# Expert rows merged on POOL, shared products in one bank, maxima taken negated, products of the identity in the waits of PE

## The edit

- `weigh`: after the fetch POOL multiplies all 16 fetched tiles of a group by their weights (one operation on 128x2048 elements) and adds them in two halvings (128x1024, then 128x512). DVE then adds one 128x512 sum to `h1` where it did 16 operations of 128x128. The weights are copied per group to `wk_now`.
- The products of both shared experts are summed in one bank, so `add_shared` is one operation; it stands after the first `choose` of step 0 of the next pass, not at the end of the pass.
- `attn_top` writes the negated maximum in one instruction; the scale is multiplied into the query's gain and offset once.
- `stay_busy` issues products of the identity with itself into a bank that is overwritten next: 12 in `attn_in`, 8 in `attn_turn`, 6 in every second `attn_turn_probs`, 6 in one `turn_chosen`, ahead of the wait; in two of these the order of waits is changed for it.

```diff
@@ -1075,7 +1076,6 @@
         qk_n = sb("qk_n", [P, 2, QT, P])
         q_t = sb("q_t", [P, W4])
         k_t = sb("k_t", [P, 2, W4])
-        top = sb("top", [P, 2, 4])
         ntop = sb("ntop", [P, 2, 4])
         z = sb("z", [P, QT, H1])
         rz = sb("rz", [P, QT, H1])
@@ -1270,14 +1270,15 @@
 
             def fetch(j, pair):
 
-                wait_apart(pool, cst, sm["merged"], j * TOP)
+                wait_apart(pool, cst, sm["merged"], j)
+                pool.wait_ge(sm["wk_step"], ONE + 3 * TOP)
+                nc.gpsimd.tensor_copy(wk_now[:, :, :], wk[:, ds(j * QT, QT), :]).then_inc(sm["idx_got"], 1)
                 nc.gpsimd.tensor_copy(idx_back[:, :].rearrange("p (t k) -> p t k", k=TOP),
                                       idx[:, ds(j * QT, QT), :]).then_inc(sm["idx_got"], 1)
-                wait_apart(pool, cst, sm["idx_got"], j + 1)
+                wait_apart(pool, cst, sm["idx_got"], j * 2 + 2)
                 for i in range(RING):
                     wait_apart(pool, cst, y_stored[i], (pair + 1) * (16 * 2 * (BS // RING)))
 
-                pool.wait_ge(sm["wk_done"], ONE + TOP)
                 for t in range(QT):
                     for c in range(TOP):
                         nc.gpsimd.indirect_dma_start(
@@ -1285,8 +1286,22 @@
                             in_offset=bass.IndirectOffsetOnAxis(ap=idx_back[:, t * TOP + c:t * TOP + c + 1], axis=0),
                         ).then_inc(sm["got"], 16)
 
+            def weigh(j):
+
+                wait_rows(pool, cst, sm["got"], j + 1)
+                nc.gpsimd.tensor_tensor(yg[:, :, :, :], yg[:, :, :, :],
+                                        wk_now[:, :, :].unsqueeze(3).broadcast_to([P, QT, TOP, P]),
+                                        ALU.mult).then_inc(sm["weighed"], 1)
+                wait_apart(pool, cst, sm["weighed"], j * 3 + 1)
+                for i, (to, of) in enumerate(((slice(0, 2), slice(2, 4)), (slice(0, 1), slice(1, 2)))):
+                    if i:
+                        wait_apart(pool, cst, sm["weighed"], j * 3 + 2)
+                    nc.gpsimd.tensor_tensor(yg[:, :, to, :], yg[:, :, to, :], yg[:, :, of, :],
+                                            ALU.add).then_inc(sm["weighed"], 1)
+
             def one_group(j, pair, more):
                 fetch(j, pair)
+                weigh(j)
                 n = [0]
 
                 def done(ins):
@@ -1346,8 +1361,8 @@
 
                 pe.wait_ge(block_in[s % RING], landed(k, s))
                 pe.wait_ge(sm["x_turned"], ONE + k * BS + s)
-                if s in (1, 2) and after_first(k):
-                    pe.wait_ge(sm["y_added"], ONE + k * SH - 2 + s)
+                if s == 2 and after_first(k):
+                    pe.wait_ge(sm["y_added"], ONE + k)
                 if s >= 3:
                     pe.wait_ge(sm["y_out"], ONE + k * BS + s - 2)
                 elif s == 0 and after_first(k):
@@ -1383,8 +1398,8 @@
 
                         if s >= 2:
                             pe.wait_ge(sm["y_out"], ONE + k * BS + s - 1)
-                        elif after_first(k):
-                            pe.wait_ge(sm["y_added"], ONE + k * SH - 1 + s)
+                        elif s == 1 and after_first(k):
+                            pe.wait_ge(sm["y_added"], ONE + k)
                     pe.wait_ge(sm["hid_done"], ONE + k * HD + 2 * s + half + 1)
                     e = pe.value_load(owner_of(k, s, half), min_val=SH, max_val=E + SH - 1)
                     for c in range(FC):
@@ -1394,30 +1409,35 @@
                     if half == 1:
                         last.then_inc(sm["y_ready"], 1)
                     return
-                j = s - BS
+                if s < S - 1:
+                    return
                 if half == 0:
-                    pe.wait_ge(sm["hid_done"], ONE + k * HD + NB + (j + 1) * FC)
-
-                    pe.wait_ge(sm["y_out"], ONE + k * BS + BS - 1 + j)
-                    if j == 0:
-                        pe.wait_ge(sm["x_turned"], ONE + k * BS + BS)
-                        pe.wait_ge(sm["ct_in"], ONE + 16 * k + 16)
-                        if not after_first(k):
-                            pe.wait_ge(sm["c_in"], ONE + 16 * 12)
+                    pe.wait_ge(sm["hid_done"], ONE + k * HD + HD)
+
+                    pe.wait_ge(sm["y_out"], ONE + k * BS + BS)
+                    pe.wait_ge(sm["ct_in"], ONE + 16 * k + 16)
+                    if not after_first(k):
+                        pe.wait_ge(sm["c_in"], ONE + 16 * 12)
                 for t in (2 * half, 2 * half + 1):
-                    if j == 0:
-                        mm(ps_y[s % 2][:, col(t)], ct[:, col(t)], b2[:, :], start=True, stop=False)
-                    for c in range(FC):
-                        last = mm(ps_y[s % 2][:, col(t)], hid[:, s % 2, c, col(t)], w2[:, j, c, :],
-                                  start=(j > 0 and c == 0), stop=(c == FC - 1))
+                    mm(ps_y[1][:, col(t)], ct[:, col(t)], b2[:, :], start=True, stop=False)
+                    for j in range(SH):
+                        for c in range(FC):
+                            last = mm(ps_y[1][:, col(t)], hid[:, j, c, col(t)], w2[:, j, c, :],
+                                      start=False, stop=(j == SH - 1 and c == FC - 1))
                 if half == 1:
-                    last.then_inc(sm["y_ready"], 1)
+                    last.then_inc(sm["y_ready"], SH)
+
+            def stay_busy(bank, n):
+
+                for _ in range(n):
+                    mm(bank[:, 0:P], ident[:, :], ident[:, :], start=True, stop=True)
 
             def attn_in(a):
 
                 pe.wait_ge(sm["f_acted"], ONE + a * QT)
                 if not isinstance(a, int) or a >= 2:
                     pe.wait_ge(sm["f_oacted"], ONE + (a - 1) * QT)
+                stay_busy(x0, 12)
                 pe.wait_ge(sm["a_silu"], ONE + a + 1)
                 for t in range(QT):
                     last = tr(x0[:, col(t)], sx[:, t, :], ident[:, :])
@@ -1432,6 +1452,8 @@
                        start=True, stop=True).then_inc(sm["a_qkv"], 1)
 
             def attn_turn(a):
+                pe.wait_ge(sm["a_bias"], ONE + a * QT + QT)
+                stay_busy(x0, 8)
                 pe.wait_ge(sm["a_norm"], ONE + a + 1)
                 for i, x in enumerate((x0, x1)):
                     for t in range(QT):
@@ -1451,9 +1473,10 @@
                 last.then_inc(sm["a_s"], 1)
 
             def attn_turn_probs(a, u):
+                pe.wait_ge(sm["a_ptc"], ONE + a * 8 + u)
+                if u % 2 == 0:
+                    stay_busy(x2, 6)
                 pe.wait_ge(sm["a_exp"], ONE + a * 8 + u + 1)
-
-                pe.wait_ge(sm["a_ptc"], ONE + a * 8 + u)
                 for c in range(4):
                     last = tr(x2[:, col(c)], p_s[:, u % 2, c, :], ident[:, :])
                 last.then_inc(sm["a_pt"], 1)
@@ -1503,8 +1526,10 @@
             def turn_chosen(f, i, t, chunks):
 
                 n = i * QT + t
+                pe.wait_ge(sm["f_ctc"], ONE + f * (3 * QT) + n)
+                if i == 0 and t == 2:
+                    stay_busy(x2, 6)
                 pe.wait_ge(sm["chosen_done"], ONE + f * (3 * QT) + n + 1)
-                pe.wait_ge(sm["f_ctc"], ONE + f * (3 * QT) + n)
                 for c in range(chunks):
                     last = tr(x2[:, col(c)], chosen[:, t % 2, col(c)], ident[:, :])
                 last.then_inc(sm["f_ct"], 1)
@@ -1692,7 +1717,7 @@
                 act.wait_ge(sm["a_ntop"], ONE + a * 8 + u + 1)
                 for c, (t, b, h) in enumerate(unit(u)[1]):
                     last = nc.scalar.activation(p_s[:, u % 2, c, :], (x0, x1)[u % 2][:, c * P:(c + 1) * P],
-                                                ACT.Exp, bias=ntop[:, u % 2, c:c + 1], scale=SCALE,
+                                                ACT.Exp, bias=ntop[:, u % 2, c:c + 1],
                                                 accum_out=z[:, t, h:h + 1])
                 last.then_inc(sm["a_exp"], 1)
 
@@ -1860,25 +1885,15 @@
             tile = lambda j, t: h1[:, ds(j * QT + t, 1), :].rearrange("p a n -> p (a n)")
             group = lambda j: h1[:, ds(j * QT, QT), :]
 
-            def add_shared(k, j):
-                v.wait_ge(sm["y_ready"], ONE + k * S + BS + j + 1)
-                v.wait_ge(sm["y_added"], ONE + k * SH + j)
-                tt(group(k), four(ps_y[j]), group(k), ALU.add).then_inc(sm["y_added"], 1)
-
-            def add_experts(a):
-
-                v.wait_ge(sm["y_added"], ONE + a * SH + SH)
-                wait_rows(v, cst, sm["got"], a + 1)
-                for c in range(TOP):
-                    if c:
-                        v.wait_ge(sm["merged"], ONE + a * TOP + c)
-                    for t in range(QT):
-                        last = stt(out=tile(a, t), in0=yg[:, t, c, :], scalar=wk[:, ds(a * QT + t, 1), c],
-                                   in1=tile(a, t), op0=ALU.mult, op1=ALU.add)
```

(35 more changed lines are left out.)

## The computation

```python
def _L0_ffn_ref(...):
    gate_probs = softmax(x @ gate_w.T)
    top_v, top_i = top_k(gate_probs, 4)
    top_v = softmax(top_v)
    combine = einsum('tk,tke->te', top_v, one_hot(top_i, 16))
    for e in range(16):
        routed = routed + combine[:, e:e + 1] * _mlp(x, re_w1[e], re_b1[e], re_w2[e], re_b2[e])
    for j in range(2):
        shared = shared + _mlp(x, se_w1[j], se_b1[j], se_w2[j], se_b2[j])
    return routed + shared / 2
def _L1_attn_ref(x, ...):          # 8 heads of 16, N = 1024
    xn = _ln(x); q, k, v = silu(xn) @ w_q + b_q, ...
    q = _ln(q, g_q, be_q) * 128 ** -0.5; k = _ln(k, g_k, be_k)
    w = softmax(einsum('bhid,bhjd->bhij', qh, kh))
    return silu(w @ vh) @ w_o + b_o
def _L1_ffn_ref(x, ...):
    acts = gelu(x @ ip.T); keep the 64 largest of 512
    process = gelu(kept @ piw.T); softmax of the 128 largest of 256, times process_values
    output = gelu(agg @ oiw.T); keep the 64 largest of 512, times output_patterns
h = h + _L0_ffn_ref(_layernorm(h)); h = h + _L1_attn_ref(_layernorm(h)); h = h + _L1_ffn_ref(h)
```

## Baseline

| | before |
|---|---|
| median of 3 runs | 4126.38 us |
| profiled execution, its own time | 4133.24 us |
| its span | 4131.5 us |
| PE / PE weight load busy | 3133.9 / 2582.1 us |
| DVE busy | 3158.6 us |
| ACT busy | 1898.7 us |
| POOL busy | 846.0 us |
| granted TensorE clock, mean | 0.817 |

### Its profile

The page is one execution under the profiler, slowest core; times in us unless marked ns, Lnnn a source line. Parts: engine busy times, 40 slices in busy tenths (PEclk is TensorE's granted clock), DMA queues, the critical chain, the costliest instruction groups (busy, mean ns, idle before and its releaser), DMA issues. The chain is left out here.

```text
span 4131.5 us, 77351 instructions
## 1 busy us (share of the span) xinstructions
PE 3133.9 (76%) x19594; PEld 2582.1 (62%) x19595; DVE 3158.6 (76%) x9366; ACT 1898.7 (46%) x5622; POOL 846.0 (20%) x1110
## 2 busy tenths in 40 slices
PE   1199999965397887887979788797888978767643
PEld 0178878863386676766767667677666767655422
DVE  5287786625101688889898898888989888899999
ACT  2174474422255554554554545455454545533311
POOL 7311111110612312213121230312303012021000
PEclk9999999977697977879787797887879788775555
DMA  2623233272452322213222232222313222100000
GB/s 88 222 74 131 83 116 127 88 235 90 141 156 76 94 58 80 81 54 95 61 76 66 69 89 57 81 65 73 89 46 88 57 68 74 44 20 11 3 3 3
DMA packets 247603, 333.80 MB, mean 81 GB/s; under 512 B 29227, under 2 KB 138047, under 8 KB 244799
## 3 DMA queue, kind: packets, MB, share of 16 engines
q1 hardware_dynamic: 222927, 264.97, 21.6%
q0 software_dynamic: 19264, 55.62, 4.2%
q10 hardware_dynamic: 5040, 8.98, 0.6%
HBM read 249.17 MB, written 92.87 MB: 83 GB/s over the span
## 5 line engine op out<-in xcount | busy, mean ns | idle before, releaser
L1966 DVE MATCH_REPLACE8 tow_work<-tow_best,tow_work 128x256 f32<-128x256 f32 (+1 forms) x1856 | 983.5, 537 | 0.0
L1960 DVE MAX8 tow_best<-tow_work 128x8 f32<-128x256 f32 (+1 forms) x1856 | 927.6, 541 | 12.9 <-issue 12.9
L1678 ACT ACTIVATE tow_hid<-tow_ps_h,tow_w1r 128x128 f32<-128x128 f32 x1536 | 422.6, 380 | 303.2 <-PE tow_ps_h L1367 290.6
L1367 PE MATMUL tow_ps_h<-tow_xs,tow_w1r 128*128 128x128 f32 x3072 | 482.4, 323 | 32.1 <-ACT tow_xs L1661 24.2
L1367 PEld LDWEIGHTS tow_ps_h<-tow_xs,tow_w1r 128*128 128x128 f32 x3072 | 452.7, 233 | 77.5 <-issue 44.3
L1391 PE MATMUL tow_ps_y<-w,tow_hid 128*128 x3072 | 407.0, 285 | 3.7 <-issue 1.2
L1391 PEld LDWEIGHTS tow_ps_y<-w,tow_hid 128*128 128x128 f32 x3072 | 382.8, 199 | 30.6 <-issue 24.6
L1283 POOL DMA_INDIRECT tow_yg<-scr_ys,tow_idx_back x256 | 251.7, 983 | 326.1 <-DMA scr_ys<-tow_ys 242.1
L1779 ACT COPY tow_ch_t<-tow_ps_x 128x512 f32<-128x512 f32 (+1 forms) x192 | 99.6, 519 | 443.0 <-PE tow_ps_x L1509 440.7
L1323 POOL TENSOR_SCALAR tow_pool_tmp<-tow_mv 128x4 f32<-128x4 f32 x16 | 3.6, 227 | 1449.5 <-DVE tow_mv L1937 1449.5
L1267 POOL DMA_INDIRECT scr_xs<-tow_xd,tow_idx_out x256 | 254.5, 994 | 88.6 <-issue 76.7
(11 more groups left out here) (244 smaller groups left out, 6292.5 us busy)
## 6 DMA issues: line engine op xcount, KB each, us to landing
tow_w1r<-in_w1b SPq DMA_DIRECT2D x384, 258.0 KB
att_rel_v<-in_pv SPq DMA_DIRECT2D x128, 256.0 KB, 2.9
tow_xr<-scr_xs SPq DMA_DIRECT2D x192, 128.0 KB
scr_ys<-tow_ys SPq DMA_DIRECT2D x192, 128.0 KB, 2.7
att_xg<-scr_xt SPq DMA_DIRECT2D x64, 256.0 KB, 2.6
scr_o<-att_o_t SPq DMA_DIRECT2D x16, 1024.0 KB, 4.9
mix_og<-scr_o SPq DMA_DIRECT2D x16, 1024.0 KB, 6.5
scr_xs<-in_wt POOLq DMA_DIRECT2D x8, 768.0 KB, 11.5
```

Of the source, the lines that this page charges most:

```text
L1367: last = mm(ps_h[n % 2][:, col(c)], w1r[:, s % RING, b, col(c)], xs[:, s % 2, col(b)], start=True, stop=True)
L1678: last = nc.scalar.activation(hid[:, s % 2, c, b * P:(b + 1) * P], ps_h[n % 2][:, c * P:(c + 1) * P], ACT.Gelu, bias=w1r[:, s % RING, b, F ...
L1960: nc.vector.max(best[:, b, :], src[b]).then_inc(sm["found"], 1)
L1966: nc.vector.match_replace(work[:, b, 0:width], best[:, b, :], src[b], GONE).then_inc(sm["cleared"], 1)
```

## Expected

It took DVE as the fullest engine (356.7 of 400 us in the steady stretch), PE second; 4126 - 95 (DVE work) - 30 (idle time), products and clock nil, gave about 4000 us; predicted 4005 us, range 3920 to 4085.

## Measured

New time over old: 0.9768, so faster.

The changed kernel took 4028.8 us (median of 3 runs, 4028.71 to 4030.45) against 4126.38 us: ratio 0.9768, 95% interval 0.9745 to 0.9791, 98 us less. The profiled execution has a span of 4027.0 us where it had 4131.5 us; DVE's busy time fell by 92.2 us (3158.6 to 3066.4), PE's rose by 28.2 us (3133.9 to 3162.1), POOL's by 126.0 us, and the mean granted clock rose from 0.817 to 0.866.

What follows compares the result with a forecast made beforehand.

Steps and rivals of the forecast that it cites:

- DVE is the fullest engine, so its saved work counts in full: 95 us.: Steady stretch, DVE busy 356.7 of 400 us: additions, one shared addition and negations save 5.9 us a group, 95 us in all.
- The merge on POOL is hidden, since POOL stood idle for 22 us before DVE's statistics.: Expert rows' weighting and adding: 9 to 13 us a group on POOL, fitting its 22 us idle; saves DVE 3.8 us.
- The shared additions lose one operation and half of 4 us of idle time a group, about 41 us.: Shared experts: one addition of 0.7 us goes; moved behind the next pass's first selection, half the idle goes, 30 us.
- The negations give 0.17 us each, 22 us in all.: Score maxima on DVE: eight negations a group at 0.17 us go, 1.4 us a group.
- The identity products cost 25 us, the clock gives as much back, together nil.: PE's waits: about 50 products a pass, 7.5 us, overrun about 25 us; a higher clock returns about that.
- the other side: PE's chain sets the passes, DVE's saving becomes waits, products add 7.5 us 16 times: say 4180 us; chance of slower 0.08.
- the main sum: Whole kernel: 4126 less 95 us of DVE work and 30 us of shared-addition idle time, about 4000 us.

## Afterwards

### Why the forecast's time came out and its account did not

The main cause of the measured 98 us is the identity products on PE: they keep TensorE's granted clock up, so that DVE waits less for PE: its waits for the attention's scores and values are 154.1 and 61.2 us without the products, 124.3 and 33.2 us with them. Without them the changed kernel took 4096.4 us, at a clock of 0.824 and not 0.866; cut from 128 columns to 4, in the same places, they left the clock at 0.812 and the kernel took 4191.4 us; with the wide ones and their order of waits alone the kernel before took 4058.1 us, 65 us less than the 4123.0 us beside it, DVE's work unchanged. The other three parts (the merge of the expert rows on POOL, the shared experts in one bank, the maxima negated in one instruction) are together worth 27 us without the products and about 29 us with them (4058.1 to 4028.8 us).

The forecast of 4005 us (3920 to 4085) holds the 4028.8 us, but two misses cancel in it, and that is luck: these three parts were put at 125 us and brought 27 to 29 us, the products were put at nil and brought 65 to 68 us.

- **DVE is the fullest engine, so its saved work counts in full: 95 us.** The work was sized well: DVE's busy time fell by 92.2 us. As a sum it did not count: with the products left out 91 us less of DVE's work brought 27 us. The part that failed is the merge, 61 of the 95 us. In eight steady passes of that kernel DVE was busy for 46.8 us less than before and idle for 20.2 us more (174.4 against 154.2 us); its waits for PE did not grow (114.6 us before, 103.6 us here), and the new one is 36.9 us of waiting for POOL's merge. The rest of the saving did count: with the products, the one bank and the negated maxima, but the merge on DVE, the kernel took 4019.4 us, 39 us less than with the products alone, for 32.5 us less of DVE's work.
- **The merge on POOL is hidden, since POOL stood idle for 22 us before DVE's statistics.** This is the step that failed, in every second group. The 22 us are a mean of some 11.5 and 28 us, and they include the 5 us of DVE's own merge, its statistics and the landing of the rows. In the short groups about 3 us were left for 7.7 us of POOL's work, and DVE waited for POOL for 67.4 us in all, about the 61 us that the merge took off DVE. With the merge back on DVE the kernel took 4019.4 us, no longer than with it on POOL. POOL's own work was put too high, at 9 to 13 us a group, and measured 7.7 us.
- **The shared additions lose one operation and half of 4 us of idle time a group, about 41 us.** With two banks and two additions at the pass's end again, the kernel took 4036.6 us, 8 us more. Most of the wait before the shared addition stayed: in eight passes it was 32.9 us over 16 additions before, and 21.7 us over 8 after, with up to 4.4 us in one.
- **The negations give 0.17 us each, 22 us in all.** Putting them back cost 11 us (4039.7 us).
- **The identity products cost 25 us, the clock gives as much back, together nil.** The balance was far from nil, 65 to 68 us of gain, and the main thing. 50 products a pass were put at 7.5 us of PE; they took 108.9 / 8 = 13.6 us, for each is two instructions of 0.136 us. Cut to 4 columns they cost 95 us against none at all (4191.4 against 4096.4 us) at a clock of 0.812. At full width they took nearly as much of PE's time (226.0 us against 240.5 us in all) and yet brought 68 us, at 0.866. Without and with the products of full width, PE's own work in eight passes fell from 1149.0 to 1063.7 us, and its instructions for the attention scores, over the whole span, from 0.197 to 0.158 us each: a set of eight takes 1.15 us at a granted clock of 1.00 and 2.07 us at 0.50, and of 48 such sets 16 took 1.15 us without the identity products and 34 with them.

The Trainium skill, page "TensorE: Matmul & The Clock Gate", section Part 1, has "the default state is throttled, and activity releases the throttle". The trace agrees in the two levels: the same eight instructions for the scores take 2.07 us at a granted clock of 0.50 (1.2 GHz) and 1.15 us at 1.00 (2.4 GHz). The section says that the clock gate follows how busy PE has been; here the busy time of the profile did not tell the clock: with narrow products PE was busy for 3356.2 us, more than in any other run, at the lowest clock, 0.812. Part of that busy time is itself the low clock's doing: the instructions for the scores took 207.8 us there and 162.3 us in the changed kernel.

The time the forecast named for the other side, 4180 us by DVE's saving turned into waits and products that lie in PE's chain, is near the 4191.4 us of the narrow products. That agreement is luck too: its own terms, 4126 us and 16 times 7.5 us, make 4246 us and not 4200. In the same way the main sum gives 4001 us, and nothing in it accounts for the 4 us up to 4005. The danger was real: with narrow products DVE's wait before the score maxima was 215.9 us in all, with none 154.1 us, with wide ones, at the higher clock, 124.3 us.

What stays open: undone one at a time, the merge, the two banks and the maxima moved the time by -9, +8 and +11 us, and no one of these three ratios lies clear of the changed kernel's interval; all three undone together cost 29 us. The one bank and the negated maxima are worth 39 us together with the merge on DVE, and 8 and 11 us when each is undone beside the merge on POOL; no run tells why. That the merge alone brings nothing was measured only beside the products. How the 95 us and what the clock gives back divide for the wide products was not measured either: no run had the clock without the products.

### What to carry to other kernels

Price work that moves from a full engine to an idle one by the wait that it may make, not only by the work: the merge took 61 us off DVE and gave it 67.4 us of waiting for POOL, while 32.5 us of DVE's work that went without such a wait came with 39 us less time. Where PE idles before short bursts and its clock stands near 0.8 of full, products that nobody reads may pay, but only if the granted clock is seen to rise; if it does not, they cost time (95 us here). Before work goes to an idle engine, look at the slack of each group and not at the mean, and take from it what stands between the data's landing and the consumer's arrival, without the work that is being moved.

### What the runs showed of the hardware that was not expected

- Identity products of 4 columns, 1600 instructions, took 240.5 us of PE, and those of 128 columns 226.0 us: with a 128x128 weight load for each (244.1 us against 213.9 us of weight load) the width bought hardly any time. At a granted clock of 1.00 twelve narrow ones took 1.40 us and twelve wide ones 1.50 us.
- The two kinds of products stood in the same places, and the granted clock was 0.812 with the narrow and 0.866 with the wide ones; with none it was 0.824.
- POOL's multiplication of 128x2048 elements with a broadcast weight took 3.61 us, 1.76 ns a column; its additions 2.35 us for 128x1024, 2.3 ns a column.
